# VectorE's order of two operations in an attention loop: low part of step k, maximum of step k+2

### What is the reference?

```python
q_lat  = einsum('bshd,hdc->bshc', q_nope, wkv_b_h[:, :NOPE])
scores = (einsum('bshc,btc->bsht', q_lat, kv_cache) + einsum('bshr,btr->bsht', q_pe, k_pe)) * SCALE
scores = where(causal[None, :, None, :], scores, NEG_INF)
attn   = softmax(scores, axis=-1)
out    = einsum('bshc,hdc->bshd', einsum('bsht,btc->bshc', attn, kv_cache), wkv_b_h[:, NOPE:])
x = x + layernorm(out.reshape(B, S, -1) @ wo.T)
x = x + layernorm(ffn(layernorm(x)))
```

### Which lines change?

In the loop over the steps VectorE issues the subtraction of the low part of step k ahead of the maximum of step k+2; before, it issued it behind. The wait that guards the reuse of the maxima (`below_ok`) stays with the maximum. No operation is added, removed or resized, and the other engines' lists are as they were.

```diff
             for p in range(PAIRS):
                 for k in range(STEPS):
+                    low_probs(k, p * STEPS + k)
                     if p * STEPS + k + 2 < PAIRS * STEPS:
                         if (k + 2) % 6 == 0 and p * STEPS + k + 2 >= 12:
                             dve.wait_ge(s["below_ok"], p * UNITS + (k + 2) // 6 - 1)
                         maxima((k + 2) % STEPS, p * STEPS + k + 2)
-                    low_probs(k, p * STEPS + k)
                     for what, j in finishes(p, k):
```

### What does the profiler show before the change?

The page is one execution under the profiler, slowest core; times in us unless marked ns, Lnnn a source line. Parts: engine busy times, 40 slices in busy tenths (PEclk is TensorE's granted clock), DMA queues, the critical chain, the costliest instruction groups (busy, mean ns, idle before and its releaser), DMA issues.

```text
span 1124.7 us, 28103 instructions
## 1 busy us (share of the span) xinstructions
PE 1005.5 (89%) x10846; PEld 856.6 (76%) x10846; DVE 895.9 (80%) x1667; ACT 789.1 (70%) x1222; POOL 575.5 (51%) x974
## 2 busy tenths in 40 slices
PE   5578998999889988997999799979998997899996
PEld 3467887888778877876888688868887885677875
DVE  5567988798888888987898789878888996667565
ACT  1257888788878887886888778878887884333221
POOL 3524555456545554555465445545555642465532
PEclk9689999999999999999999999999999999999999
DMA  4039999999899999999999999999989997001100
GB/s 116 0 82 180 174 179 157 181 182 172 159 179 178 162 166 192 174 156 176 170 178 163 166 176 175 169 160 193 174 156 171 181 187 170 19 1 37 38 10 29
DMA packets 594194, 159.99 MB, mean 142 GB/s; under 512 B 580880, under 2 KB 593808, under 8 KB 594064
## 3 DMA queue, kind: packets, MB, share of 16 engines
q1 hardware_dynamic: 594064, 158.23, 81.0%
HBM read 13.47 MB, written 2.10 MB: 14 GB/s over the span
## 4 chain that ended last, share of the span: by engine, by line
PE 38%; DVE 31%; DMA 13%; POOL 10%; issue 4%; ACT 2%; SPq 1%; POOLq 0%; DVEq 0%; ACTq 0%
DMA probT<-prob 12%; DVE prob L1291 11%; DVE scores L1283 7%; PE scores L708 5%; DVE negmax L1286 5%; PE scores L710 4%; PE scores L709 4%; PE scores L623 3%; PE latent L731 2%; PE scores L624 2%; PE scores L625 2%; PE shared L623 2%; PE shared L624 2%; PE shared L625 2%; PE latent L733 2%
## 5 line engine op out<-in xcount | busy, mean ns | idle before, releaser
L1291 DVE TENSOR_TENSOR prob<-prob 128x640 f16<-128x640 f32 (+7 forms) x384 | 368.1, 959 | 1.5 <-ACT prob L966 1.5
L1017 ACT ACTIVATE prob<-scores,negmax 128x640 f32<-128x640 f32 (+7 forms) x384 | 330.0, 859 | 12.5 <-DVE negmax L1283 6.3
L966 ACT ACTIVATE prob<-prob 128x640 f16<-128x640 f32 (+7 forms) x384 | 309.1, 805 | 11.9 <-ACT prob L1017 0.4
L708 PE MATMUL scores<-kT_hi,q_hi 128*128 128x512 f32 (+2 forms) x688 | 279.8, 407 | 11.5 <-DVE q_lo L1271 8.2
L731 PE MATMUL latent<-v_hi,probT 128*128 128x65 f16 x2176 | 246.0, 198 | 47.5 <-DMA probT<-prob 46.6
L1283 DVE CUSTOM_DVE_ANT_0 scores<-scores,mask 128x640 f32<-128x640 f32 (+7 forms) x256 | 219.4, 857 | 78.9 <-PE scores L710 78.0
L731 PEld LDWEIGHTS latent<-v_hi,probT 128*128 128x128 f16 x2176 | 198.4, 97 | 101.0 <-DMA probT<-prob 61.8
L709 PE MATMUL scores<-kT_lo,q_hi 128*128 128x512 f32 (+2 forms) x688 | 246.5, 358 | 0.0
L710 PE MATMUL scores<-kT_hi,q_lo 128*128 128x512 f32 (+2 forms) x688 | 246.2, 358 | 0.0
L732 PE MATMUL latent<-v_lo,probT 128*128 128x64 f16 x2176 | 242.4, 193 | 0.0
L733 PE MATMUL latent<-v_hi,probT 128*128 128x65 f16 x2176 | 241.1, 194 | 0.0
(11 more groups left out here) (189 smaller groups left out, 1895.9 us busy)
## 6 DMA issues: line engine op xcount, KB each, us to landing
probT<-prob SPq DMA_TRANSPOSE x384, 4.2
out_T<-L_attn_x SPq DMA_DIRECT2D x4, 512.0 KB, 4.0
wqn<-L_attn_wq SPq DMA_DIRECT2D x8, 256.0 KB, 4.1
wo_sb<-L_attn_wo SPq DMA_DIRECT2D x16, 128.0 KB, 3.3
x_res<-L_attn_x SPq DMA_DIRECT2D x4, 512.0 KB, 3.9
out<-result SPq DMA_DIRECT2D x8, 256.0 KB, 2.1
wqr<-L_attn_wq SPq DMA_DIRECT2D x16, 64.0 KB, 3.6
w_int<-L_ffn_wq_down SPq DMA_DIRECT2D x2, 352.0 KB, 4.0
```

Source lines behind the costliest of these rows:

```text
L708: pe.matmul(dst, qh, kh, start=True, stop=False)
L966: return act.activation(dst, src, ACT.Copy, **kw)
L1017: act.activation(prob[:, k % PROB_SLOTS, 0:w], scores[:, k % SCORE_SLOTS, 0:w], ACT.Exp, bias=negmax[:, r, part:part + 1], scale=-1.0 if s ...
L1291: dve.tensor_tensor(split_of(k, 1), prob[:, k % PROB_SLOTS, 0:w], split_of(k, 0), ALU.subtract)\
```

### How long did it take before?

| | |
|---|---|
| time, median of 3 runs | 1124.06 us (1122.89 to 1126.65) |
| the profiled execution: time / span | 1126.53 / 1124.7 us |
| TensorE busy | 1005.5 us (89%) |
| VectorE busy | 895.9 us (80%) |
| ScalarE busy | 789.1 us (70%) |
| GpSimd busy | 575.5 us (51%) |
| DMA queue of the transposes, share of 16 engines | 81.0% |

### What was predicted before the run?

No attention engine has much to spare; VectorE and ScalarE meeting every step would set the pace. Mismatch 16 + 32 + 8 = 56 us, half returned, gives +28 us: 1152 us, range 1112 to 1195, 0.70 for slower.

### Faster or slower?

New time over old: 1.0047, so close to no change.

With the low part first the kernel takes 1130.5 us (median of 7 runs, 1127.85 to 1131.81) against 1124.15 us: a ratio of 1.0047, 95% interval 1.0031 to 1.0063. It is slower by half a per cent, some 6 us.

A forecast was written before the change was run, and what follows sets the result against it.

The forecast's parts named there:

- every step becomes a meeting of VectorE and ScalarE: Attention loop: low part k and exponential k+1 start together, so each step lasts as long as the longer engine's part.
- Its price, put at 56 us from the widths of the steps: Mismatched step widths: 16 us in units 0, 32 in units 1, 2 and 7, 8 in units 3 and 6.
- half of it, 28 us, comes back: Low parts filling VectorE's waits for scores and earlier transposes shortening TensorE's 40.5 us return half, leaving +28 us.
- the earlier start of the transposes brings it back: Attention loop: transposes start one maximum earlier, which should shorten TensorE's 40.5 us of waits; part of the returned half.
- The other side, 1104 us: Score and transpose waits set the pace: up to some 80 us gained, a quarter giving about 1104; faster had 0.22.

### Why the forecast had the sign right and the size wrong

The forecast was 28 us slower; it came out 6 us slower. The main cause of so small a loss: two delays of nearly the same size that lie for the most part in the same units and do not add. The attention runs through 8 pairs of heads, each pair in 8 units of 6 steps. The new order (low part first) by itself costs 37.1 us: with the loads of the head weights left out, it takes 1127.4 us against 1090.3 us with the old order. But the old order already lost 34.5 us to those loads, which stand in units 0 and 1 in the queue of the transposes and hold the transposes up, and the new order loses only about 3 us to them. What is left is 37.1 - 34.5 + 3.1, about 6 us.

Where they meet is units 0 to 2 of each pair: nearly all that the old order loses to the loads lies there (4.7 of 4.8 us a pair), and so does most of what the new order costs by itself (3.3 of 5.1 us). With the loads these take 43.3 to 44.3 us in all five kernels that were run: the old order, the new one, low part first in units 1 to 3 alone or in units 0 and 7 alone, and the old order slowed by idle work on VectorE. Without the loads they take 39.5 us in the old order, 41.4 us in the slowed one and 42.8 us in the new one. So in the new order these units come out 0.8 us a pair ahead of the old one; units 3 to 6 together change by 0.2 us, and what makes the kernel slower is unit 7, where no loads stand: 13.88 against 12.13 us.

- **That every step becomes a meeting of VectorE and ScalarE** was right in the main: over some 333 steps VectorE waits 149 times for a high part, 97.0 us in all (1.5 us in the whole execution before), and ScalarE 119 times for a maximum, 65.7 us at the masked ones (3.3 us before) and 15.7 us at the others. With the weight loads left out the waits are much the same (93.8 us, and 72.7 us at the masked ones).
- **Its price, put at 56 us from the widths of the steps,** is shown by no run alone. Without the loads the new order costs 37.1 us, but that is already net of VectorE's waits for scores that it fills (68.2 us in the old order without the loads, none in the new, 100 to 820 and 100 to 860 us), which the forecast counted with the return. By unit, a pair loses 5.1 us there: unit 0 was put at 2 us and lost 1.40; units 1, 2 and 7 at 1.33 each and lost 1.34, 0.54 and 1.68; units 3 and 6 at 0.5 and showed -0.27 and 0.08; units 4 and 5 at nothing and showed -0.07 and 0.40.
- **That half of it, 28 us, comes back** is the step that failed. If the price was 56 us, some 50 of them came back. The loads alone, whose cost falls from 34.5 to 3.1 us, gave back 31.4 us, 85% of the 37.1 us and more than the forecast gave to transposes and scores together. On VectorE the waits before and after nearly cancel: 97.0 us for high parts came, and 104.6 us for scores went (105.7 to 1.1 us). The half was a guess that asked neither where the waits lie nor what causes them. TensorE's 40.5 us of waits for transposes lie in units 1 and 2 of each pair (39.7 of the 46.6 us between the end of the first unit and that of the last), behind the weight loads: without these the waits were 4.7 us, VectorE's for scores 68.2 us in place of 105.7, and the kernel was 34.5 us faster under the old order.
- **That the earlier start of the transposes brings it back** is not shown, and much of it needs no earlier start. In the old order slowed by idle work in units 0, 1 and 7, no low part is any earlier, and yet the loads cost 21.9 us in place of 34.5, and 0.39 us in place of 2.33 in the slowed unit 1. So the slower loop itself gives the queue the time it lacked.
- **The other side, 1104 us, if the waits for scores and transposes set the pace,** did not come: the waits for scores did vanish (67.9 to 0.3 us), but the meeting took their place.

The gain isn't a matter of each unit's own order alone: low part first in units 1 to 3 alone gave 1127.98 us, in units 0 and 7 alone 1124.48 us, and in the latter unit 1, in the old order, was the one that won (12.52 against 15.13 us).

Open: whether the loads delay the transposes by the time their issue takes or by their share of the transfers. The old order moved 173 GB/s with the loads and 174 without them (100 to 800 us), so the 5.5 MB that were left out (159.99 - 154.48 MB) would be 32 us of transfer at that rate, which fits the 34.5 us as well. In unit 1 the transfers were slower with the loads than without (160 against 172 GB/s, means over the pairs), which speaks for the issue; in unit 2 they were faster (182 against 176). No run here parts the two.

### What carries over to other kernels?

An operation that one in-order engine does ahead of need is a buffer between two engines; when it went here, most steps took the longer of the two engines' parts, and units of unequal widths lost most (1.40 and 1.68 us in units 0 and 7, nothing in unit 4, whose widths are 6, 5, 6). Before adding the price of a new wait to the time, find where in the loop the old waits lie and what causes them: two limits on the same stretch need not add, and here units 0 to 2 took some 44 us with the loads under every order. The time by unit also shows what is worth trying next: the loads in the transposes' queue cost the old order 34.5 us, 3%. What is saved when they are issued from elsewhere, and not left out, was not run.

### What was not expected of the hardware?

A transpose DMA of the kernel before keeps the issuing queue busy for 1.2 to 3.6 us (median 1.6), so at 2.0 to 2.6 us a step it has little time to spare, and with eight loads of 0.6 to 1.4 us in one pair the transposes of unit 1 are issued up to 5.7 us late (means of six pairs), though they still land 3.0 to 5.5 us after their issue.
